# A mixture-of-scales layer with adapters: the first entry's m made for two rows of W at a time, chunk groups in pairs, rows of x moved in halves

## The chip, the cores and the metric

The kernel runs on one core of a Trainium2 chip. The metric is the device time of one execution in microseconds (us).

## The reference, cut to what matters

x is 8 entries of 512 x 2048 (float32). Each entry has an adapter number a; A has rank 16, and there are 8 experts' scales.

```python
Bx = einsum('bni,bri->bnr', x, B[a])
y = einsum('bnr,bor->bno', Bx, A[a])             # scaling is 1
routing = softmax(y @ gate_w.T)                  # 8 experts, per row
f = y * (routing @ in_channel_scale) @ sign(weight).T * (routing @ out_channel_scale) + bias
out = x + f
```

For one adapter everything between Bx and the output scale is linear in (Bx x routing), 16 x 8 = 128 rows, so `m = g.T @ sign(W).T` (128 x 2048) is made once per adapter and each entry needs only its 128-row product with m.

## The kernel before

W (16 tiles of 128 rows) streams in while ScalarE takes its sign, TensorE transposes it into `sign_w_T`, and VectorE evicts it. In the same prologue TensorE transposes the first entry's x (`transpose_x0`), multiplies it by B (`product_x`), and makes the first m (`first_m`) in 16 parts: four quarters of 512 columns by four quarters of the 16 chunks of the contraction, each chunk twice (high and low part of g). The engines' orders are written out by hand and held together by semaphores. After it, the entries run in order of their adapter, 16 slots of 128 x 512 outputs each. In a slot TensorE makes the output scale and the product with m, transposes two chunks of the next entry's x, and in slots 1, 3, 5 and 7 multiplies a group of four chunks by B; where the next entry has another adapter (3 of the 7), it also makes a share of the next m. ScalarE evicts, VectorE and GpSimd scale and add, and the SyncE queue stores a quarter of the columns and loads that of the next entry but one into its place.

Of the kernel before, what the change touches and what calls it, by code (L numbers as in the profile page):

```python
# [25 lines left out]
def adaln_ffn(nc, x, ids, lora_a, lora_b, weight, bias, gate_w, ics, ocs, out):  # L26
# [18 lines left out]
    XTB = 8  # L45
    assert CQ * CT == P and BW <= CT and XTB == 2 * CQ
# [7 lines left out]
    with ExitStack() as ctx:  # L54
# [116 lines left out]
        stored = [[sem(f"stored{i}_{q}") for q in range(Q - 1)] for i in range(2)]  # L171
        stored_half = [[sem(f"stored{i}_last{h}") for h in range(2)] for i in range(2)]
# [62 lines left out]
        GROUP = {1: 0, 3: 1, 5: 2, 7: 3}  # L235
# [13 lines left out]
        SPLIT = {3: 2, 4: 3, 9: Q, 10: Q + 1, 12: Q + 2, 13: Q + 3}  # L249
# [42 lines left out]
        def _(sp):  # L292
# [6 lines left out]
            def load_x(src, par, q, tiles=slice(0, T)):  # L299
                sp.dma_start(xb[:, par, tiles, q * QW:(q + 1) * QW],  # L300
                             src[:, tiles, q * QW:(q + 1) * QW]).then_inc(x_in[par][q], 16)

# [3 lines left out]
            def load_x_last(src, par):  # L306
                for h in halves:
                    load_x(src, par, Q - 1, h)
# [3 lines left out]
            for w in range(WT):  # L312
                if w == 1:
                    sp.dma_start(brows[:], lora_b.rearrange("a r i -> (a r) i")).then_inc(b_in, 16)
                if w == 3:
                    sp.wait_ge(order_ok, 3)
                    first = entry(x_v, 0)
                if w in X_LOAD and X_LOAD[w] == Q - 1:
                    load_x_last(first, 0)
                elif w in X_LOAD:  # L320
                    load_x(first, 0, X_LOAD[w])
                if w == 4:
                    sp.dma_start(ofull, ocs.rearrange("e (j n) -> (e j) n", n=P)).then_inc(ocs_in, 16)
                if w >= 4:

                    sp.wait_ge(sign_ok, w - 3)
                sp.dma_start(xb[:, 1, w % 4, :], w_v[w]).then_inc(w_in[w % 4], 16)
# [10 lines left out]
            for q in range(Q - 1):  # L338
                load_x(second, 1, q)
            load_x_last(second, 1)  # L340

            def last_block(k, here, q):

                for t in range(T):
                    if q == Q - 1 or t == T - 1:
                        sp.wait_ge(out_ok, k.at(UN, OSB + dve_tiles(T * q + t)))
                        sp.wait_ge(pool_out_ok, pool_tiles(T * q + t))
                    if q == Q - 1:
                        sp.dma_start(here[:, t:t + 1, q * QW:(q + 1) * QW],
                                     xb[:, k.par, t:t + 1, q * QW:(q + 1) * QW]).then_inc(stored_half[k.par][t // 2], 16)  # L350
                if q < Q - 1:
                    sp.dma_start(here[:, :, q * QW:(q + 1) * QW],
                                 xb[:, k.par, :, q * QW:(q + 1) * QW]).then_inc(stored[k.par][q], 16)

            def body(k, ahead, ahead2):
# [3 lines left out]
                for q in range(Q):  # L359
# [3 lines left out]
                    if q == Q - 1:  # L363
                        for h, tiles in enumerate(halves):
                            sp.wait_ge(out_ok, k.at(UN, OSB + T * q + tiles.stop))
                            sp.dma_start(here[:, tiles, q * QW:(q + 1) * QW],
                                         xb[:, k.par, tiles, q * QW:(q + 1) * QW]).then_inc(stored_half[k.par][h], 16)
                        if ahead2:
                            for h, tiles in enumerate(halves):
                                sp.wait_ge(stored_half[k.par][h], k.half(16, 16))  # L370
                                load_x(after, k.par, q, tiles)
                        continue
                    sp.wait_ge(out_ok, k.at(UN, OSB + T * (q + 1)))
                    sp.dma_start(here[:, :, q * QW:(q + 1) * QW],
                                 xb[:, k.par, :, q * QW:(q + 1) * QW]).then_inc(stored[k.par][q], 16)
                    if ahead2:

                        sp.wait_ge(stored[k.par][q], k.half(16, 16))
                        load_x(after, k.par, q)

            entries(body)
            for par in range(2):
                for q in range(Q - 1):
                    sp.wait_ge(stored[par][q], 16 * (NB // 2))
                for h in range(2):

                    sp.wait_ge(stored_half[par][h], 16 * (NB // 2 + (1 if par == 1 else 0)))
# [141 lines left out]
        def _(act):  # L529
# [3 lines left out]
            def evac_x(u, tr, free):  # L533
                act.wait_ge(xtr_done, tr)
                if free is not None:
                    act.wait_ge(bx_done, free)
                nc.scalar.activation(xT[:, u % XTB], psT[:, u % 2, :].rearrange("p (t n) -> p t n", t=T), ACT.Copy).then_inc(xT_ok, 1)  # L537

# [26 lines left out]
            def evac_x0(*chunks):  # L565
                for u in chunks:
                    evac_x(u, u + 1, u // CQ - 1 if u >= XTB else None)

# [27 lines left out]
            evac_x0(0, 1, 2)  # L596
            sign_w(3)
            evac_x0(3)
            first_high(2)
            sign_w(4)  # L600
            first_high(3)
            sign_w(5)
            evac_x0(4, 5)
            sign_w(6)
            evac_x0(6, 7)
            sign_w(7)
# [4 lines left out]
            sign_w(8)  # L611
            evac_x0(8, 9)
            first_high(Q)
            sign_w(9)
            evac_x0(10, 11)
            first_high(Q + 1)
# [3 lines left out]
            sign_w(12)  # L620
            evac_x0(14, 15)
            first_high(Q + 2)
            sign_w(13)
            evac_m0(1)
            first_high(Q + 3)
            sign_w(14)
            evac_acc(Q)
            sign_w(15)
            exps(1)
            evac_m0(2)  # L630
            evac_x(C, C + 1, Q)
            evac_x(C + 1, C + 2, Q)
# [5 lines left out]
            for u in (C + 2, C + 3):  # L638
                evac_x(u, u + 1, Q)

            def body(k, ahead, ahead2):
                new = news[k.k + 1] if ahead else None
                for s in range(UN):
                    q, t = divmod(s, T)
                    if ahead and s == FOLD:
                        evac_acc(k.at(Q, 2 * Q))
                    u = unit(FIRST, s, ahead, ahead2)
                    if u is not None:
                        evac_x(u, k.at(C, C + u + 1), k.at(Q, Q + u // CQ - 1))
# [16 lines left out]
                    if u is not None:  # L666
                        evac_x(u, k.at(C, C + u + 1), k.at(Q, Q + u // CQ - 1))
# [13 lines left out]
        def _(dve):  # L681
# [102 lines left out]
            evac_bt(3)  # L784
            evac_w(1)
            dve.wait_ge(gfold_done, 1)
            V.tensor_copy(folds[:, :, R:BW], psA[:, 0:NA * E].rearrange("p (a e) -> p a e", a=NA)).then_inc(folds_ok, 1)
            g_low(0, 0, 1)
            evac_w(2)
# [53 lines left out]
            for w in range(3, WT):  # L843
# [42 lines left out]
        def _(pe):  # L886
            mm = nc.tensor.matmul

            def transpose_x(u, par, loaded, free):

                if loaded is not None:
                    pe.wait_ge(x_in[par][u // CQ], 2 * loaded if u // CQ == Q - 1 else loaded)
# [7 lines left out]
            def product_x(grp, par, ready):  # L900


                pe.wait_ge(xT_ok, ready)
                for jj in range(CQ):
                    i = mm(psA[jj * CT:(jj + 1) * CT, :], bcur[:, par, grp * CQ + jj, :],  # L905
                           xT[:, (grp * CQ + jj) % XTB].rearrange("p t n -> p (t n)"), start=(grp == 0), stop=(grp == Q - 1))
# [9 lines left out]
            def product_m(q, chunks, par, to=psM[:]):  # L916
                for c in chunks:
                    for part in range(2):
                        i = mm(to, g[:, par, part, c, :], wt8[:, c // 2, c % 2, q * QW:(q + 1) * QW],  # L919
# [73 lines left out]
            transpose_w(2)  # L993
# [9 lines left out]
            def first_m(*parts):  # L1003

                for n in parts:
                    q, t = divmod(n, T)
                    if t == 0:
                        pe.wait_ge(wt_ok, T * (q + 1))
                        if q == 0:
                            pe.wait_ge(bt_ok, 2)  # L1010
                    if q == 0:
                        pe.wait_ge(glow_ok, t + 1)
                    if t == 0 and q >= 2:
                        pe.wait_ge(m_ok, q - 1)
                    i = product_m(q, range(t * CQ, (t + 1) * CQ), 0, psM2[q % 2])
                    if t == T - 1:
                        i.then_inc(m_done, 1)


            pe.wait_ge(bt_ok, Q)  # L1020
            transpose_x0(0, 1, 2, 3)
            transpose_w(3)
            pe.wait_ge(bcur_ok, 3)
            product_x(0, 0, CQ)
            first_m(0)
            transpose_w(4)
            first_m(1)
            transpose_x0(4, 5)
            first_m(2)
            transpose_w(5)  # L1030
            transpose_x0(6, 7)
            transpose_w(6)
            first_m(3)
            product_x(1, 0, 2 * CQ)
            transpose_w(7)
            transpose_x0(8, 9)
            first_m(4)
            transpose_w(8)
            first_m(5)
            transpose_x0(10, 11)  # L1040
            transpose_w(9)
            first_m(6)
            product_x(2, 0, 3 * CQ)
            transpose_w(10)
            transpose_x0(12, 13)
            first_m(7)
            transpose_w(11)
            transpose_x0(14, 15)
            first_m(8)
            transpose_w(12)  # L1050
            first_m(9)
            product_x(3, 0, 4 * CQ)
            transpose_w(13)
            first_m(10)
            transpose_w(14)
            first_m(11)
            fold_tiles(1, 0)
            transpose_w(15)
            first_m(12, 13)
            transpose_x1(0, 1)  # L1060
            first_m(14)
            transpose_pr(2, None, psR0)
            first_m(15)
# [4 lines left out]
            def body(k, ahead, ahead2):  # L1068
# [11 lines left out]
                def slots(new):  # L1080
                    for s in range(UN):
# [14 lines left out]
                        if ahead and s in GROUP:  # L1096
                            if GROUP[s] == 0:
                                pe.wait_ge(bcur_ok, k.at(3, 6))
                            product_x(GROUP[s], 1 - k.par, k.at(C, C + CQ * (GROUP[s] + 1)))
# [51 lines left out]
```

## Time and profile before

| | before |
|---|---|
| median of 3 runs | 406.18 us (405.96 to 406.21) |
| the profiled execution, its own time | 407.55 us |
| its span | 405.7 us |
| busy: TensorE, VectorE, ScalarE, GpSimd | 377.5, 211.7, 213.1, 249.4 us |
| TensorE busy from 60 to 80 us | 19.21 us |
| TensorE busy from 80 to 100 us | 19.86 us |
| TensorE busy from 200 to 300 us | 98.44 us |
| mean granted TensorE clock | 0.996 |
| moved by DMA | 87.99 MB, mean 217 GB/s |

The span is the time between the first and the last instruction of the profiled execution, and all busy times belong to it. Matmuls overlap in the records, so a busy time says that the engine had work, not that it ran at its peak. In the chain of waits a piece's time is what it added to the chain.

### The profile page before, as it was taken

Reading aid. Unit: us, or ns where it says so; the run is one execution under the profiler, and the core shown is the slowest. Engines: PE = TensorE matmul, PEld = TensorE weight load, DVE = VectorE, ACT = ScalarE, POOL = GpSimd, SP = SyncE. Lnnn points to the kernel's source line nnn. Section 1 sums busy time; section 2 is a strip of 40 time slices with the busy share of each in tenths; the row PEclk is TensorE's granted clock in tenths of the full one; section 3 lists DMA queues with packets and bytes.
Section 4 is the critical chain, followed back from the end, with each engine's and each line's share of the span. In section 5 each row is a group of like instructions: output and inputs, shape, how many; then the busy total and the mean of one; then the engine's idle time right before and its main releaser. Section 6 shows DMA issues by size and latency. Waiting matters only on the chain.

```text
span 405.7 us, 6217 instructions
## 1 busy us (share of the span) xinstructions
PE 377.5 (93%) x1998; PEld 198.3 (49%) x1998; DVE 211.7 (52%) x407; ACT 213.1 (53%) x356; POOL 249.4 (61%) x240
## 2 busy tenths in 40 slices
PE   1878899999989999999999999999999999999894
PEld 1745455655545445454545445455555455454341
DVE  4552234156942354356942354356942454456995
ACT  1667885466733334466843334466834234465552
POOL 3351015999999232299899332299899341299263
PEclk9999999999999999999999999999999999999998
DMA  8999996806766253457766263357766264453557
GB/s 263 412 410 411 411 416 214 312 22 238 259 209 209 103 209 112 146 164 244 269 208 208 105 207 116 145 172 242 263 214 206 101 207 132 158 173 135 184 209 259
DMA packets 39150, 87.99 MB, mean 217 GB/s; under 512 B 2874, under 2 KB 4026, under 8 KB 36794
## 3 DMA queue, kind: packets, MB, share of 16 engines
q1 hardware_dynamic: 39082, 87.40, 60.3%
q8 instruction: 20, 0.33, 0.3%
q10 hardware_dynamic: 32, 0.13, 0.1%
q14 instruction: 16, 0.13, 0.1%
HBM read 53.67 MB, written 33.55 MB: 215 GB/s over the span
## 4 chain that ended last, share of the span: by engine, by line
PE 75%; DMA 14%; ACT 5%; issue 2%; DVE 2%; ACTq 1%; SPq 0%; DVEq 0%
PE ps_pre L1112 22%; PE ps_m L919 21%; PE ps_x_T L896 12%; PE ps_p_T L905 7%; DMA x_rows<-in_L_ffn_weight_dram 7%; PE ps_oscale L1110 6%; DMA x_rows<-in_x_dram 3%; DMA out_dram<-x_rows 3%; PE ps_pre L919 3%; ACT scaled L563 2%; ACT scaled L659 2%; PE ps_p_T L913 2%; DMA x_T<-fn_in_channel_scale_dram 1%; DVE ps_pre L873 1%; PE ps_oscale L938 1%
## 5 line engine op out<-in xcount | busy, mean ns | idle before, releaser
L463 POOL TENSOR_TENSOR x_rows<-x_rows,bias_rows 128x512 f32<-128x512 f32 x128 | 158.0, 1274 | 10.9 <-DMA bias_rows<-in_L_ffn_bias_dram 10.9
L873 DVE TENSOR_TENSOR ps_pre<-ps_pre,scaled 128x512 f32<-128x512 f32 x120 | 83.6, 697 | 138.8 <-ACT scaled L659 105.7
L1112 PE MATMUL ps_pre<-m_rows,p_T 128*128 128x512 f32 x256 | 130.9, 592 | 0.4 <-DVE x_rows L864 0.4
L537 ACT ACTIVATE x_T<-ps_x_T 128x512 f32<-128x512 f32 x128 | 74.9, 597 | 97.2 <-PE ps_x_T L896 96.8
L919 PE MATMUL ps_m<-sign_w_T,g_parts 128*128 128x512 fp8e4 x448 | 103.9, 379 | 0.7 <-ACT scaled L659 0.7
L659 ACT ACTIVATE scaled<-ps_oscale 128x512 f32<-128x512 f32 x120 | 71.4, 595 | 36.5 <-PE ps_oscale L1110 36.4
L896 PEld LDWEIGHTS ps_x_T<-ident,x_rows 128*128 128x128 f32 x512 | 59.8, 140 | 57.3 <-issue 32.5
L864 DVE TENSOR_TENSOR x_rows<-ps_pre,x_rows 128x512 f32<-128x512 f32 x120 | 82.8, 690 | 3.2
L489 POOL TENSOR_TENSOR g_parts<-g_full,g_parts 128x512 f16<-128x512 f32 x24 | 27.8, 1159 | 86.7 <-ACT g_parts L531 86.7
L896 PE MATMUL ps_x_T<-ident,x_rows 128*128 128x128 f32 x512 | 76.1, 276 | 2.4 <-DMA x_rows<-in_x_dram 1.8
L919 PEld LDWEIGHTS ps_m<-sign_w_T,g_parts 128*128 128x128 f16 x448 | 42.6, 98 | 58.0 <-issue 14.2
L436 POOL TENSOR_TENSOR g_full<-a_cols,in_scale_entry 128x512 f32<-128x512 f32 x32 | 42.3, 1330 | 29.7 <-DVE g_parts L735 26.2
L1112 PEld LDWEIGHTS ps_pre<-m_rows,p_T 128*128 128x128 f32 x256 | 48.9, 191 | 10.3 <-issue 2.0
L1110 PE MATMUL ps_oscale<-out_scale_stack,r_T 72*128 72x512 bf16 x120 | 45.8, 382 | 1.3 <-ACT scaled L659 0.6
L563 ACT ACTIVATE scaled<-x_rows 128x2048 fp8e4<-128x2048 f32 x16 | 30.5, 1913 | 9.3 <-DMA x_rows<-in_L_ffn_weight_dram 7.4
L905 PE MATMUL ps_p_T<-x_T,bx_logit_weights_now 128*32 128x512 f32 x256 | 34.1, 605 | 0.0
L1110 PEld LDWEIGHTS ps_oscale<-out_scale_stack,r_T 72*128 72x128 bf16 x120 | 12.2, 102 | 26.1 <-ACT scaled L659 16.0
L531 ACT ACTIVATE g_parts<-g_full 128x512 f16<-128x512 f32 x32 | 20.1, 628 | 0.0
L524 POOL TENSOR_TENSOR x_rows<-x_rows,scaled 128x512 f32<-128x512 f32 x8 | 10.2, 1269 | 13.5 <-DVE scaled L873 13.5
L919 PE MATMUL ps_pre<-sign_w_T,g_parts 128*128 128x512 fp8e4 x64 | 15.0, 379 | 0.8 <-DVE sign_w_T L730 0.8
L730 DVE COPY sign_w_T<-ps_oscale 128x1024 f16<-128x1024 f16 x8 | 5.5, 690 | 18.3 <-PE ps_oscale L938 18.3
L730 DVE COPY sign_w_T<-ps_pre 128x1024 f16<-128x1024 f16 x8 | 5.5, 690 | 14.0 <-PE ps_pre L938 14.0
(114 smaller groups left out, 178.4 us busy)
## 6 DMA issues: line engine op xcount, KB each, us to landing
x_rows<-in_x_dram SPq DMA_DIRECT2D x24, 1024.0 KB, 5.2
out_dram<-x_rows SPq DMA_DIRECT2D x24, 1024.0 KB, 4.2
x_rows<-in_L_ffn_weight_dram SPq DMA_DIRECT2D x16, 1024.0 KB, 12.1
x_rows<-in_x_dram SPq DMA_DIRECT2D x16, 512.0 KB, 4.9
out_dram<-x_rows SPq DMA_DIRECT2D x14, 512.0 KB, 6.3
a_cols<-in_L_cond_A_dram SPq DMA_DIRECT2D x1, 1024.0 KB, 6.7
m_rows<-in_L_cond_B_dram SPq DMA_DIRECT2D x1, 1024.0 KB, 10.6
bias_rows<-in_L_ffn_bias_dram SPq DMA_DIRECT2D x1, 1024.0 KB, 9.9
```

The costliest lines, as they stand in the source:

```text
L436: nc.gpsimd.tensor_tensor(gtmp[:, grp % 2].rearrange("p c (r e) -> p c r e", e=E), cols.unsqueeze(3).broadcast_to([P, CQ, R, E]), icsb[:]. ...
L463: nc.gpsimd.tensor_tensor(xs, xs, biasb[:, q * QW:(q + 1) * QW], ALU.add).then_inc(xbias_ok, 1)
L537: nc.scalar.activation(xT[:, u % XTB], psT[:, u % 2, :].rearrange("p (t n) -> p t n", t=T), ACT.Copy).then_inc(xT_ok, 1)
L563: nc.scalar.activation(sgn[:, w % 2, :], xb[:, 1, w % 4, :], ACT.Sign, saturate=False).then_inc(sign_ok, 1)
L659: nc.scalar.activation(scaled[:, s % OSB, :], os_bank(ahead, s), ACT.Copy).then_inc(oscale_ok, 1)
L864: V.tensor_tensor(xs, psPre[:, bank(k, s)], xs, ALU.add).then_inc(out_ok, 1)
L873: V.tensor_tensor(to, pre, by, ALU.mult).then_inc(mul_done, 1)
L896: i = nc.tensor.transpose(psT[:, u % 2, t * P:(t + 1) * P], xb[:, par, t, u * P:(u + 1) * P], ident[:])
L905: i = mm(psA[jj * CT:(jj + 1) * CT, :], bcur[:, par, grp * CQ + jj, :], xT[:, (grp * CQ + jj) % XTB].rearrange("p t n -> p (t n)"), start= ...
L919: i = mm(to, g[:, par, part, c, :], wt8[:, c // 2, c % 2, q * QW:(q + 1) * QW], start=(c == 0 and part == 0), stop=(c == C - 1 and part == 1))
L1110: mm(os_bank(ahead, s), rT[:, k.par, t, :], oparts[:, sl], start=True, stop=True).then_inc(os_done, 1)
L1112: mm(psPre[:, bank(k, s)], pT[:, k.par, t, :], m[:, sl], start=True, stop=True).then_inc(pre_done, 1)
```

## The change

- The first m is made in eight halves of a quarter (256 columns, two rows of W), each in four parts by chunks, so 256 matmuls of 256 columns instead of 128 of 512. `first_m`'s first argument is now the half, the others its parts.
- `product_x` takes eight chunks at a time (two groups of four), in slots 3 and 7, and `x_T` has 12 buffers instead of 8.
- Loads and stores of x go in halves of a quarter (two of the four row tiles).
- The orders of ScalarE, VectorE and TensorE in the prologue are written anew.

```diff
-    XTB = 8
-    assert CQ * CT == P and BW <= CT and XTB == 2 * CQ
+    XTB = 12
+    GQ = 2 * CQ
+    G = C // GQ
+    assert CQ * CT == P and BW <= CT and XTB == GQ + CQ
...
-        stored = [[sem(f"stored{i}_{q}") for q in range(Q - 1)] for i in range(2)]
-        stored_half = [[sem(f"stored{i}_last{h}") for h in range(2)] for i in range(2)]
+        stored = [[[sem(f"stored{i}_{q}_{h}") for h in range(2)] for q in range(Q)] for i in range(2)]
...
-        GROUP = {1: 0, 3: 1, 5: 2, 7: 3}
+        GROUP = {3: 0, 7: 1}
...
-        SPLIT = {3: 2, 4: 3, 9: Q, 10: Q + 1, 12: Q + 2, 13: Q + 3}
+        SPLIT = {2: 2, 3: 3, 9: Q, 10: Q + 1, 12: Q + 2, 13: Q + 3}
...
+            def store_half(dst, par, q, h, tiles):
+                sp.dma_start(dst[:, tiles, q * QW:(q + 1) * QW],
+                             xb[:, par, tiles, q * QW:(q + 1) * QW]).then_inc(stored[par][q][h], 16)
+
+            def load_half(src, par, q, h):
+                sp.dma_start(xb[:, par, halves[h], q * QW:(q + 1) * QW],
+                             src[:, halves[h], q * QW:(q + 1) * QW]).then_inc(x_in[par][q], 16)
+
+            def load_x(src, par, q):
+                for h in range(2):
+                    load_half(src, par, q, h)
...
-                    if q == Q - 1 or t == T - 1:
+                    if q == Q - 1 or t % 2 == 1:
                         sp.wait_ge(out_ok, k.at(UN, OSB + dve_tiles(T * q + t)))
                         sp.wait_ge(pool_out_ok, pool_tiles(T * q + t))
-                    if q == Q - 1:
-                        sp.dma_start(here[:, t:t + 1, q * QW:(q + 1) * QW],
-                                     xb[:, k.par, t:t + 1, q * QW:(q + 1) * QW]).then_inc(stored_half[k.par][t // 2], 16)
-                if q < Q - 1:
-                    sp.dma_start(here[:, :, q * QW:(q + 1) * QW],
-                                 xb[:, k.par, :, q * QW:(q + 1) * QW]).then_inc(stored[k.par][q], 16)
+                        store_half(here, k.par, q, t // 2, slice(t, t + 1) if q == Q - 1 else halves[t // 2])
+
+            def refill(k, after, q, h):
+
+                sp.wait_ge(stored[k.par][q][h], k.half(16, 16))
+                load_half(after, k.par, q, h)
...
+                    for h in range(2):
+                        sp.wait_ge(out_ok, k.at(UN, OSB + T * q + halves[h].stop))
+                        store_half(here, k.par, q, h, halves[h])
+
+                        if ahead2 and (q, h) != (0, 0):
+                            refill(k, after, *((q, 0) if h else (q - 1, 1)))
+                if ahead2:
+                    refill(k, after, Q - 1, 1)
...
-            def evac_x(u, tr, free):
-                act.wait_ge(xtr_done, tr)
-                if free is not None:
-                    act.wait_ge(bx_done, free)
-                nc.scalar.activation(xT[:, u % XTB], psT[:, u % 2, :].rearrange("p (t n) -> p t n", t=T), ACT.Copy).then_inc(xT_ok, 1)
+            def evac_x(e, u):
+
+                n = C * e + u
+                act.wait_ge(xtr_done, n + 1)
+                if n >= XTB:
+
+                    act.wait_ge(bx_done, (n - XTB) // GQ + 1)
+                nc.scalar.activation(xT[:, n % XTB], psT[:, u % 2, :].rearrange("p (t n) -> p t n", t=T), ACT.Copy).then_inc(xT_ok, 1)
...
+            first_high(2)
+            evac_x0(0, 1)
             sign_w(3)
-            evac_x0(3)
-            first_high(2)
+            evac_x0(2, 3)
+            first_high(3)
             sign_w(4)
-            first_high(3)
+            evac_x0(4, 5)
             sign_w(5)
-            evac_x0(4, 5)
+            evac_x0(6, 7)
             sign_w(6)
-            evac_x0(6, 7)
-            sign_w(7)
 
             act.wait_ge(btr_done, Q)
             act.wait_ge(bcur_ok, 6)
             evac_m0(0)
-            sign_w(8)
+            sign_w(7)
             evac_x0(8, 9)
             first_high(Q)
+            evac_x0(10, 11)
+            sign_w(8)
+            first_high(Q + 1)
             sign_w(9)
-            evac_x0(10, 11)
-            first_high(Q + 1)
+            evac_m0(1)
             sign_w(10)
             evac_x0(12, 13)
             sign_w(11)
-            sign_w(12)
             evac_x0(14, 15)
             first_high(Q + 2)
+            sign_w(12)
+            first_high(Q + 3)
             sign_w(13)
-            evac_m0(1)
-            first_high(Q + 3)
+            evac_acc(G)
             sign_w(14)
-            evac_acc(Q)
+            evac_m0(2)
             sign_w(15)
             exps(1)
-            evac_m0(2)
-            evac_x(C, C + 1, Q)
-            evac_x(C + 1, C + 2, Q)
+            evac_x(1, 0)
+            evac_x(1, 1)
 
             nc.scalar.activation(scaled[0:1, 0, 0:1], ident[0:1, 0:1], ACT.Copy).then_inc(oscale_ok, 1)
             act.wait_ge(ostack_in, 16 * K2 // E)
             evac_pr(0, 1, psR0)
             evac_m0(Q - 1)
-            for u in (C + 2, C + 3):
-                evac_x(u, u + 1, Q)
+            for u in (2, 3):
+                evac_x(1, u)
 
...
             evac_bt(3)
+            g_low(0, 0, 1)
             evac_w(1)
             dve.wait_ge(gfold_done, 1)
             V.tensor_copy(folds[:, :, R:BW], psA[:, 0:NA * E].rearrange("p (a e) -> p a e", a=NA)).then_inc(folds_ok, 1)
-            g_low(0, 0, 1)
-            evac_w(2)
             g_low(0, 1, 2)
...
-            for w in range(3, WT):
+            for w in range(2, WT):
                 evac_w(w)
...
-                    pe.wait_ge(x_in[par][u // CQ], 2 * loaded if u // CQ == Q - 1 else loaded)
+                    pe.wait_ge(x_in[par][u // CQ], 2 * loaded)
...
-            def product_x(grp, par, ready):
-
-
-                pe.wait_ge(xT_ok, ready)
-                for jj in range(CQ):
-                    i = mm(psA[jj * CT:(jj + 1) * CT, :], bcur[:, par, grp * CQ + jj, :],
-                           xT[:, (grp * CQ + jj) % XTB].rearrange("p t n -> p (t n)"), start=(grp == 0), stop=(grp == Q - 1))
+            def product_x(e, grp):
+
+                pe.wait_ge(xT_ok, C * e + GQ * (grp + 1))
+                for c in range(GQ * grp, GQ * (grp + 1)):
+                    jj = c % CQ
+                    i = mm(psA[jj * CT:(jj + 1) * CT, :], bcur[:, e % 2, c, :],
+                           xT[:, (C * e + c) % XTB].rearrange("p t n -> p (t n)"), start=(c < CQ), stop=(c >= C - CQ))
                 i.then_inc(bx_done, 1)
...
-            def product_m(q, chunks, par, to=psM[:]):
+            def product_m(q, chunks, par, to=psM[:], cols=slice(0, QW)):
+                sl = slice(q * QW + cols.start, q * QW + cols.stop)
                 for c in chunks:
                     for part in range(2):
-                        i = mm(to, g[:, par, part, c, :], wt8[:, c // 2, c % 2, q * QW:(q + 1) * QW],
+                        i = mm(to[:, cols], g[:, par, part, c, :], wt8[:, c // 2, c % 2, sl],
                                start=(c == 0 and part == 0), stop=(c == C - 1 and part == 1))
                 return i
...
-            transpose_w(2)
...
-            def first_m(*parts):
-
-                for n in parts:
-                    q, t = divmod(n, T)
+            def first_m(n, *parts):
+
+                q, h = divmod(n, 2)
+                for t in parts:
                     if t == 0:
-                        pe.wait_ge(wt_ok, T * (q + 1))
-                        if q == 0:
+                        pe.wait_ge(wt_ok, 2 * (n + 1))
+                        if n == 0:
                             pe.wait_ge(bt_ok, 2)
-                    if q == 0:
+                        if h == 0 and q >= 2:
+                            pe.wait_ge(m_ok, q - 1)
+                    if n == 0:
                         pe.wait_ge(glow_ok, t + 1)
-                    if t == 0 and q >= 2:
-                        pe.wait_ge(m_ok, q - 1)
-                    i = product_m(q, range(t * CQ, (t + 1) * CQ), 0, psM2[q % 2])
-                    if t == T - 1:
+                    i = product_m(q, range(t * CQ, (t + 1) * CQ), 0, psM2[q % 2], slice(h * QW // 2, (h + 1) * QW // 2))
+                    if h == 1 and t == T - 1:
                         i.then_inc(m_done, 1)
 
+            first_m(0, 0)
+            transpose_w(2)
...
             pe.wait_ge(bt_ok, Q)
-            transpose_x0(0, 1, 2, 3)
+            transpose_x0(0, 1)
+            first_m(0, 1)
+            transpose_x0(2, 3)
+            first_m(0, 2)
             transpose_w(3)
+            first_m(0, 3)
+            first_m(1, 0, 1)
+            transpose_w(4)
+            transpose_x0(4, 5)
+            first_m(1, 2)
+            transpose_x0(6, 7)
+            first_m(1, 3)
+            transpose_w(5)
             pe.wait_ge(bcur_ok, 3)
-            product_x(0, 0, CQ)
-            first_m(0)
-            transpose_w(4)
-            first_m(1)
-            transpose_x0(4, 5)
-            first_m(2)
-            transpose_w(5)
-            transpose_x0(6, 7)
+            product_x(0, 0)
+            first_m(2, 0)
             transpose_w(6)
-            first_m(3)
-            product_x(1, 0, 2 * CQ)
+            first_m(2, 1, 2)
             transpose_w(7)
+            first_m(2, 3)
             transpose_x0(8, 9)
-            first_m(4)
+            first_m(3, 0)
+            transpose_x0(10, 11)
+            first_m(3, 1, 2)
             transpose_w(8)
-            first_m(5)
-            transpose_x0(10, 11)
+            first_m(3, 3)
             transpose_w(9)
-            first_m(6)
-            product_x(2, 0, 3 * CQ)
+            first_m(4, 0)
             transpose_w(10)
+            first_m(4, 1, 2)
             transpose_x0(12, 13)
-            first_m(7)
+            first_m(4, 3)
             transpose_w(11)
             transpose_x0(14, 15)
-            first_m(8)
+            first_m(5, 0)
             transpose_w(12)
-            first_m(9)
-            product_x(3, 0, 4 * CQ)
+            product_x(0, 1)
+            first_m(5, 1, 2)
             transpose_w(13)
-            first_m(10)
+            first_m(5, 3)
+            first_m(6, 0)
             transpose_w(14)
-            first_m(11)
             fold_tiles(1, 0)
+            first_m(6, 1, 2)
             transpose_w(15)
-            first_m(12, 13)
+            first_m(6, 3)
             transpose_x1(0, 1)
-            first_m(14)
+            first_m(7, 0, 1)
             transpose_pr(2, None, psR0)
-            first_m(15)
+            first_m(7, 2, 3)
             transpose_x1(2, 3)
...
-                            product_x(GROUP[s], 1 - k.par, k.at(C, C + CQ * (GROUP[s] + 1)))
+                            product_x(k.k + 1, GROUP[s])
```

## Rows read from the trace of the kernel before

**Rows 1.** Windows from 20 to 60 us: stretch, length, busy time by engine, clock, DMA.

```profile
core 0: us, PE busy (x) PEld busy (x) DVE busy (x) ACT busy (x) POOL busy (x), PEclk, DMA share, GB/s
...
20.00:40.00 20.00, 16.31 (x122) 9.34 (x122) 7.93 (x15) 15.26 (x17) 7.33 (x11) 1.00 1.03 410
40.00:60.00 20.00, 18.09 (x134) 10.82 (x135) 5.56 (x9) 16.27 (x17) 2.68 (x2) 1.00 1.02 415
```

**Rows 2.** Chain of waits in the prologue: start us, us, what.

```profile
68.49 3.63 PE ps_pre L919 x16
```

**Rows 3.** Chain of waits, slots 1 and 2 of a later entry.

```profile
171.61 0.99 PE ps_p_T L905 x8
172.61 0.59 PE ps_x_T L896 x4
...
173.41 0.86 PE ps_pre L1112 x2
174.27 0.44 PE ps_x_T L896 x4
...
174.85 0.66 PE ps_x_T L896 x4
```

More of the change, by code:

```diff
@@ L297, in entry @@
                 return dram[bass.ds(b, 1)].rearrange("b p t h -> (b p) t h")
-            def load_x(src, par, q, tiles=slice(0, T)):
-                sp.dma_start(xb[:, par, tiles, q * QW:(q + 1) * QW],
-                             src[:, tiles, q * QW:(q + 1) * QW]).then_inc(x_in[par][q], 16)
             halves = [slice(0, T // 2), slice(T // 2, T)]
-            def load_x_last(src, par):
-                for h in halves:
-                    load_x(src, par, Q - 1, h)
+            def store_half(dst, par, q, h, tiles):
[7 more added lines that the diff above has]
+                    load_half(src, par, q, h)
             sp.dma_start(idrow[:], ids.rearrange("(a b) -> a b", a=1)).then_inc(ids_in, 16)
@@ L317, in _ @@
                     first = entry(x_v, 0)
-                if w in X_LOAD and X_LOAD[w] == Q - 1:
-                    load_x_last(first, 0)
-                elif w in X_LOAD:
+                if w in X_LOAD:
                     load_x(first, 0, X_LOAD[w])
@@ L337, in _ @@
             second = entry(x_v, 1)
-            for q in range(Q - 1):
+            for q in range(Q):
                 load_x(second, 1, q)
-            load_x_last(second, 1)
             def last_block(k, here, q):
                 for t in range(T):
-                    if q == Q - 1 or t == T - 1:
+                    if q == Q - 1 or t % 2 == 1:
                         sp.wait_ge(out_ok, k.at(UN, OSB + dve_tiles(T * q + t)))
                         sp.wait_ge(pool_out_ok, pool_tiles(T * q + t))
-                    if q == Q - 1:
-                        sp.dma_start(here[:, t:t + 1, q * QW:(q + 1) * QW],
-                                     xb[:, k.par, t:t + 1, q * QW:(q + 1) * QW]).then_inc(stored_half[k.par][t // 2], 16)
-                if q < Q - 1:
-                    sp.dma_start(here[:, :, q * QW:(q + 1) * QW],
-                                 xb[:, k.par, :, q * QW:(q + 1) * QW]).then_inc(stored[k.par][q], 16)
+                        store_half(here, k.par, q, t // 2, slice(t, t + 1) if q == Q - 1 else halves[t // 2])
+            def refill(k, after, q, h):
+                sp.wait_ge(stored[k.par][q][h], k.half(16, 16))
+                load_half(after, k.par, q, h)
             def body(k, ahead, ahead2):
@@ L362, in body @@
                         continue
[L363 to L379, printed above, removed]
+                    for h in range(2):
[5 more added lines that the diff above has]
+                    refill(k, after, Q - 1, 1)
             entries(body)
             for par in range(2):
[L383 to L387, printed above, removed]
+                for q in range(Q):
+                    for h in range(2):
+                        more = 1 if par == 1 and q == Q - 1 else 0
+                        sp.wait_ge(stored[par][q][h], 16 * (NB // 2 + more))
         @block.gpsimd
@@ L566, in evac_x0 @@
                 for u in chunks:
-                    evac_x(u, u + 1, u // CQ - 1 if u >= XTB else None)
+                    evac_x(0, u)
             def first_high(n):
@@ L595, in _ @@
             first_high(1)
-            evac_x0(0, 1, 2)
+            first_high(2)
+            evac_x0(0, 1)
             sign_w(3)
-            evac_x0(3)
-            first_high(2)
+            evac_x0(2, 3)
+            first_high(3)
             sign_w(4)
-            first_high(3)
+            evac_x0(4, 5)
             sign_w(5)
-            evac_x0(4, 5)
+            evac_x0(6, 7)
             sign_w(6)
-            evac_x0(6, 7)
-            sign_w(7)
             act.wait_ge(btr_done, Q)
@@ L645, in body @@
                     if ahead and s == FOLD:
-                        evac_acc(k.at(Q, 2 * Q))
+                        evac_acc(k.at(G, 2 * G))
                     u = unit(FIRST, s, ahead, ahead2)
                     if u is not None:
-                        evac_x(u, k.at(C, C + u + 1), k.at(Q, Q + u // CQ - 1))
+                        evac_x(k.k + 1, u)
                     if ahead and s == PTR:
@@ L666, in body @@
                     if u is not None:
-                        evac_x(u, k.at(C, C + u + 1), k.at(Q, Q + u // CQ - 1))
+                        evac_x(k.k + 1, u)
                     if ahead2 and s - 1 in GSLOT:
```

## Prediction

> TensorE bounds the kernel almost everywhere: 98.4 us busy of the 100 from 200 us on (the table above). The exception is the prologue, where it waits for rows of W that the DMA queues and ScalarE's sign bring: idle 3.7 us and 1.9 us in the two stretches from 20 to 60 us, 5.6 us in all [rows 1].
>
> The prologue's m needs four rows of W before a product can start, now two. The work is the same: 16 products of 512 columns took 3.63 us [rows 2], 0.227 us each, so one of 256 columns should take some 0.11 us. Twice as many instructions may add 1 us, an estimate, as each still loads weights. Less m is left behind the last row of W, five eighths of a quarter instead of a whole one, and the gaps before it can be filled. I estimate that a bit over half of the 5.6 us goes, 3.2 us, less 1 us for the smaller products: 2.2 us, all on the path, since entry 0 waits for m.
>
> Pairs of groups: a group's eight matmul passes took 0.99 us and the four transposes behind them 0.59 us, against 0.44 us elsewhere [rows 3]. Two passes of 512 columns over the whole array cost 0.86 us [rows 3], so a group's start costs 0.13 us and its end 0.15 us. Two switches go per entry: 0.56 us times 7 entries, 3.9 us. Some comes back: where no product lies between the transposes of two slots, the second four wait for ScalarE's eviction, start 0.14 us late and take 0.66 us [rows 3]. In slot 5 this is new; I charge 0.15 us per entry, 1.1 us. Net 2.8 us. Halved stores and loads move no bytes and no chain.
>
> Sum: 406.2 - 2.2 - 2.8 = 401.2 us.
>
> The strongest way to a slower end: each slot 5 loses the full 0.36 us (2.5 us) and no switch gains, while the halved products cost 0.05 us each more than half of a whole one in the part where TensorE has no idle time (3 us) and W's order leaves its idle time as it is: 411.7 us.
>
> I predict 401.2 us, 8 in 10 between 398.8 and 404.2 us; faster by over 0.2% 0.89, within 0.2% 0.05, slower 0.06.

## The result, and the profile after

The change made the kernel slower.

| | before | after |
|---|---|---|
| median | 406.18 us (6 runs, 405.96 to 406.44) | 412.21 us (6 runs, 409.01 to 413.65) |
| ratio | 1 | 1.0136 (95%: 1.0111 to 1.0161) |
| own time of the profiled execution | 407.55 us | 413.65 us |
| its span | 405.7 us | 411.8 us |
| entry 0's first product with the output scale begins at | 77.9 us | 89.6 us |
| from there to the end of the span | 327.8 us | 322.2 us |

The two last rows divide the loss: the prologue became 11.8 us longer (77.88 to 89.64), and everything behind it 5.6 us shorter. Both profiled executions took 1.4 us more than their medians, so such parts are those of one execution each and do not add up to the medians.

Windows of the kernel after, in the columns of [rows 1] (stretch, length, busy time by engine, granted TensorE clock, DMA share, GB/s):

```profile
20.00:40.00 20.00, 16.94 (x148) 13.96 (x149) 6.66 (x10) 13.71 (x17) 7.80 (x11) 0.91 1.03 410
40.00:60.00 20.00, 16.02 (x159) 14.00 (x157) 5.60 (x11) 13.79 (x14) 2.68 (x2) 1.00 0.93 365
60.00:80.00 20.00, 15.31 (x136) 10.96 (x136) 7.84 (x18) 10.79 (x11) 12.17 (x10) 0.90 0.52 171
80.00:100.00 20.00, 18.78 (x117) 13.34 (x118) 5.32 (x12) 9.90 (x19) 19.82 (x18) 0.84 0.50 187
```

TensorE's idle time from 20 to 60 us went from 5.6 us [rows 1] to 7.0 us, and from 60 to 80 us from 0.8 to 4.7 us. The clock was 1.00 in all these stretches before. Now it is 0.91, 0.90 and 0.84 in three of them. Summed, (1 - clock) times length is 7.0 us of full-speed time; this is a bound on what the clock cost, as a part of it fell into time in which TensorE was idle.

What ScalarE waited for from 12 to 78 us, first before, then after (reader and tile, what it waited for, us in total, times, longest):

```profile
ACT scaled L563 <- DMA x_rows<-in_L_ffn_weight_dram: 7.4, 4, 2.7
ACT x_T L537 <- PE ps_x_T L896: 5.7, 4, 3.0
```

```profile
ACT x_T L533 <- PE ps_x_T L891: 11.9, 5, 3.0
...
ACT scaled L559 <- DMA x_rows<-in_L_ffn_weight_dram: 1.9, 1, 1.9
```

Before, the longer of these two waits was for rows of W to land: the signs ran at the pace of the loads. After, it is the one for TensorE's transposes of x, and W lies in its buffers meanwhile. ScalarE's timeline shows one such place (start us, us, line, operation, idle time before it and its releaser), first before, then after:

```profile
42.40 1.91 ACT L563 ACTIVATE scaled<-x_rows 128x2048 fp8e4<-128x2048 f32 x1 [2.60 <-DMA x_rows<-in_L_ffn_weight_dram]
...
63.50 1.93 ACT L563 ACTIVATE scaled<-x_rows 128x2048 fp8e4<-128x2048 f32 x1
```

```profile
39.79 1.94 ACT L559 ACTIVATE scaled<-x_rows 128x2048 fp8e4<-128x2048 f32 x1
44.67 1.08 ACT L533 ACTIVATE x_T<-ps_x_T 128x512 f32<-128x512 f32 x2 [2.94 <-PE ps_x_T L891]
45.64 0.63 ACT L524 ACTIVATE g_parts<-g_full 128x512 f16<-128x512 f32 x1
46.42 1.09 ACT L533 ACTIVATE x_T<-ps_x_T 128x512 f32<-128x512 f32 x2
47.39 1.91 ACT L559 ACTIVATE scaled<-x_rows 128x2048 fp8e4<-128x2048 f32 x1
...
72.60 1.91 ACT L559 ACTIVATE scaled<-x_rows 128x2048 fp8e4<-128x2048 f32 x1
```

The L563 and L559 lines are signs of W. The sign at 47.39 is that of row tile 8. In the order of the change it stands behind four evictions of x, whose transposes stand on TensorE behind pieces of m; before, it began at 42.40 us. The first two of these four chunks were transposed on TensorE at 40.41 us before and at 44.03 us after, there right behind a piece of m:

```profile
40.41 1.04 PE L896 MATMUL ps_x_T<-ident,x_rows 128*128 128x128 f32 x8
```

```profile
43.16 1.04 PE L915 MATMUL ps_pre<-sign_w_T,g_parts 128*128 128x256 fp8e4 x8
44.03 1.04 PE L891 MATMUL ps_x_T<-ident,x_rows 128*128 128x128 f32 x8
```

The last sign begins at 72.60 us, before at 63.50. Entry 1's x takes the buffers of W, so its load starts only after the last sign, and the chain of waits of the kernel after goes on:

```profile
72.60 1.92 ACT scaled L559
...
76.07 5.00 DMA x_rows<-in_x_dram
...
81.11 1.97 PE ps_x_T L891 x8
83.08 3.37 PE ps_pre L915 x16
...
87.11 1.75 PE ps_pre L915 x16
```

TensorE sat idle 3.7 us for that load:

```profile
PE ps_x_T L891 <- DMA x_rows<-in_x_dram: 3.7, 1, 3.7
```

Then 16 products of 256 columns took 3.37 us, and 16 more, once the clock was back, 1.75 us. The same chain in a later entry, beside [rows 3]:

```profile
182.53 0.44 PE ps_x_T L891 x4
182.97 0.08 issue
183.05 0.66 PE ps_x_T L891 x4
...
185.22 1.85 PE ps_p_T L900 x16
187.07 0.59 PE ps_x_T L891 x4
...
190.69 0.87 PE ps_x_T L891 x8
```

A pair of groups takes 1.85 us where two groups took 1.98 (twice 0.99), and is followed once by slow transposes (0.59 us) where two groups were twice. At 190.69 are the eight transposes between slots 4 and 5, where a group stood before and none does now: 0.87 us, twice 0.44, so no wait came there. The eight in front of slot 1, where a group also went, took 0.87 us too (at 180.58 us).

### The profile page after: what moved, and what is told of

It reads as the page before. It is cut to its first block, busy times and chain, and to the rows that moved or that the text cites. A ratio compares the mean times of both kernels' runs of the same rounds, so it can differ in the third digit from the quotient of the medians.

```text
span 411.8 us, 6619 instructions
## 1 busy us (share of the span) xinstructions
PE 379.3 (92%) x2126; PEld 216.2 (52%) x2126; DVE 213.1 (52%) x407; ACT 211.9 (51%) x356; POOL 250.2 (61%) x240
## 4 chain that ended last, share of the span: by engine, by line
PE 82%; ACT 8%; issue 3%; DMA 3%; DVE 2%; ACTq 1%; SPq 0%; DVEq 0%
PE ps_pre L1116 24%; PE ps_m L915 23%; PE ps_x_T L891 13%; PE ps_p_T L900 8%; PE ps_oscale L1114 6%; ACT scaled L559 3%; PE ps_pre L915 2%; ACT scaled L655 2%; ACT x_T L533 2%; DMA x_T<-fn_in_channel_scale_dram 1%; PE ps_p_T L908 1%; DMA x_rows<-in_x_dram 1%; PE ps_pre L934 1%; PE ps_p_T L924 1%; PE ps_oscale L934 1%
## 5 line engine op out<-in xcount | busy, mean ns | idle before, releaser
L533 ACT ACTIVATE x_T<-ps_x_T 128x512 f32<-128x512 f32 x128 | 73.7, 597 | 98.3 <-PE ps_x_T L891 97.4
L915 PE MATMUL ps_m<-sign_w_T,g_parts 128*128 128x512 fp8e4 (+1 forms) x512 | 105.9, 356 | 5.1 <-DVE sign_w_T L726 2.9
L891 PEld LDWEIGHTS ps_x_T<-ident,x_rows 128*128 128x128 f32 x512 | 61.5, 143 | 46.3 <-issue 33.2
L915 PEld LDWEIGHTS ps_m<-sign_w_T,g_parts 128*128 128x128 f16 x512 | 49.0, 99 | 60.0 <-issue 16.2
L891 PE MATMUL ps_x_T<-ident,x_rows 128*128 128x128 f32 x512 | 74.5, 278 | 4.2 <-DMA x_rows<-in_x_dram 3.7
L559 ACT ACTIVATE scaled<-x_rows 128x2048 fp8e4<-128x2048 f32 x16 | 30.6, 1913 | 3.9 <-DMA x_rows<-in_L_ffn_weight_dram 1.9
L900 PE MATMUL ps_p_T<-x_T,bx_logit_weights_now 128*32 128x512 f32 x256 | 32.0, 618 | 0.3 <-ACT x_T L533 0.3
L915 PE MATMUL ps_pre<-sign_w_T,g_parts 128*128 128x256 fp8e4 x128 | 17.5, 291 | 0.0
L545 ACT ACTIVATE p_rows<-ps_p_T 128x512 f32<-128x512 f32 x8 | 4.8, 597 | 21.1 <-PE ps_p_T L900 21.1
```

What stands on the lines that cost most here:

```text
L533: nc.scalar.activation(xT[:, n % XTB], psT[:, u % 2, :].rearrange("p (t n) -> p t n", t=T), ACT.Copy).then_inc(xT_ok, 1)
L559: nc.scalar.activation(sgn[:, w % 2, :], xb[:, 1, w % 4, :], ACT.Sign, saturate=False).then_inc(sign_ok, 1)
L891: i = nc.tensor.transpose(psT[:, u % 2, t * P:(t + 1) * P], xb[:, par, t, u * P:(u + 1) * P], ident[:])
L900: i = mm(psA[jj * CT:(jj + 1) * CT, :], bcur[:, e % 2, c, :], xT[:, (C * e + c) % XTB].rearrange("p t n -> p (t n)"), start=(c < CQ), stop ...
L915: i = mm(to[:, cols], g[:, par, part, c, :], wt8[:, c // 2, c % 2, sl], start=(c == 0 and part == 0), stop=(c == C - 1 and part == 1))
```

## Experiments

Each was timed together with the kernel before on one chip: the first four on one (before: 406.43 us), the last two on another (before: 406.09 us). Starts and waits are those of one profiled execution each.

**The prologue put back.** The orders of ScalarE, VectorE and TensorE ahead of entry 0 as before, m in products of 512 columns; pairs, 12 buffers and halves of x stay.

```diff
-            first_m(0, 0)
-            transpose_w(2)
...
+            transpose_w(2)
+            transpose_x0(0, 1, 2, 3)
+            transpose_w(3)
+            first_m(0)
...
+            product_x(0, 0)          # where product_x(1, ...) stood
...
+            product_x(0, 1)          # where product_x(3, ...) stood
```

> The changed kernel with the prologue alone put back: the orders of ScalarE, VectorE and TensorE before entry 0 as they were, m in products of 512 columns; pairs of groups (in the prologue too, where the second and the fourth group stood), 12 buffers and the halves of x stay. Theory, the new order of the prologue costs all of the loss and the rest of the change gains: entry 0 begins at 78 us after the span's start instead of 89.7, its part behind stays at the 322 us that the changed kernel takes, the time is 400 to 401.5 us, the clock has no stretch at half rate between 20 and 90 us. Rival, the pairs or the halves of x cost something in the steady entries that the prologue hides: 406 us or more.

Measured: 402.12 us (402.04 to 403.07), ratio to before 0.9903 (0.9884 to 0.9922). Entry 0 began at 78.2 us, and the part behind it took 322.0 us, both as the theory had it; the time is 0.6 us above its range. The new prologue thus costs 10.1 us of the median (412.21 less 402.12), and the rest of the change is a gain of 4.3 us. One point missed: the clock did fall, to 0.83 in the mean of 20 to 40 us, and entry 0 still began within 0.3 us of where it had. VectorE's new order was put back only together with the others, so what it did by itself is not shown.

**The same, with m in 256 columns.** 16 products of 256 in each place of 8 of 512, a quarter's left half in its first two places and the right half in the last two.

```diff
-                    i = product_m(q, range(t * CQ, (t + 1) * CQ), 0, psM2[q % 2])
+                    h, c = divmod(2 * t * CQ, C)
+                    i = product_m(q, range(c, c + 2 * CQ), 0, psM2[q % 2], slice(h * QW // 2, (h + 1) * QW // 2))
```

> As the run with the prologue put back, but m's products stay at 256 columns, 256 of them instead of 128; at each place where 8 products of 512 stood, 16 of 256 stand, and a quarter still waits for four rows of W. Theory, the width is innocent (8 products of 256 columns took 0.87 us in the chain of waits of the changed kernel, 8 of 512 took 1.73 us before): 0 to 0.6 us above the run with 512 columns. Rival, twice as many products with their weight loads cost TensorE real time where the prologue has no slack: 2 us or more above it.

Measured: 403.86 us (402.90 to 406.04), 1.7 us above the last one: between the two forecasts. In the profiled run entry 0 began at 79.1 us, 0.9 us later; the chain has 16 products of 256 at 1.75 us, against 1.73 us for 8 of 512, so where they follow each other closely the narrower products cost next to nothing. With this order m's second step needs all four parts of g, and TensorE waited 1.4 us for one, which the run with 512 columns did not. The runs at a mean clock of 0.980 to 0.984 took 405.1 to 406.0 us, those at 0.993 and 0.996 402.9 to 403.8. How the 1.7 us divide between width, that wait and the clock stays open; the width can't be the cause of a loss of 10 us.

**ScalarE's signs first.** The kernel after with ScalarE's order alone altered.

```diff
-            evac_x0(0, 1)
             sign_w(3)
+            evac_x0(0, 1)
...
             sign_w(7)
+            sign_w(8)
             evac_x0(8, 9)
             first_high(Q)
+            sign_w(9)
             evac_x0(10, 11)
-            sign_w(8)
             first_high(Q + 1)
-            sign_w(9)
...
```

> The changed kernel with ScalarE's order alone altered: nearly each sign of a row of W is moved ahead of the evictions of x that stood before it, so that only the sign's two buffers hold it. TensorE's order, m's width, pairs and halves stay. Theory, the loss is ScalarE's queue (a sign waits behind evictions whose transposes stand behind pieces of m on TensorE): the sign of the last row of W begins at 64 to 67 us instead of 72.6, entry 0 at 80 to 83 us, the time is 402 to 406 us. Rival, TensorE's own order or its clock holds the prologue whatever ScalarE does: the last sign at 71 us or later, 410 us or more.

Measured: 406.36 us (404.32 to 408.98), 5.9 us less than the change. The last sign began at 66.2 us instead of 72.6, entry 0 at 84.5 instead of 89.6 (later than expected, and the time 0.4 us above its range; the profiled execution was 2.0 us above the median, 408.33 us). ScalarE again waits for W where it can (four times, 5.1 us instead of 1.9), from 12 to 78 us:

```profile
ACT x_T L533 <- PE ps_x_T L891: 9.2, 5, 3.9
ACT scaled L559 <- DMA x_rows<-in_L_ffn_weight_dram: 5.1, 4, 1.8
```

The rival, that TensorE's own order holds the prologue whatever ScalarE does, falls. What is left shows in its chain of waits: the load of entry 1's x (TensorE waited 3.1 us for it) and the slow clock behind it. TensorE also waited 3.2 us for a part of g from VectorE (1.5 us in the kernel after, no such wait before).

```profile
69.69 5.76 DMA x_rows<-in_x_dram
75.46 0.04 issue
75.50 1.97 PE ps_x_T L891 x8
77.47 3.41 PE ps_pre L915 x16
```

**Entry 1's first transposes behind the rest of m.** The kernel after, with this alone (ScalarE's evictions of the two chunks moved with their transposes, behind its last eviction of m):

```diff
             first_m(6, 3)
-            transpose_x1(0, 1)
             first_m(7, 0, 1)
             transpose_pr(2, None, psR0)
             first_m(7, 2, 3)
-            transpose_x1(2, 3)
+            transpose_x1(0, 1, 2, 3)
```

> The changed kernel with one thing moved: the transposes of entry 1's first two chunks of x, for which TensorE waited 3.7 us idle and then ran at half clock to 86 us, now stand behind the rest of m (and their evictions on ScalarE behind the last eviction of m). Theory A, this wait and the half clock behind it are a part of the loss, some 4 to 5 us: 407 to 408.5 us. Theory B, the late signs of W alone set the end of the prologue and this wait only overlaps with it: 411 us or more. If the half clock were all of the loss, the time would be near 401 us.

Measured: 407.69 us (405.35 to 408.65), 4.5 us less than the change. TensorE no longer waits for the load, and the stretch from 80 to 90 us runs at a clock of 1.00. Theory A holds.

**Pairs of groups alone**, with 12 buffers, on the kernel before: loads and stores of x in whole quarters (the last in halves), as before.

```diff
-        GROUP = {1: 0, 3: 1, 5: 2, 7: 3}
+        GROUP = {3: 0, 7: 1}
```

> The kernel before with the pairs of groups and the 12 buffers alone: prologue order and m as before, loads and stores of x in whole quarters (the last in halves) as before. The part from entry 0 to the end took 327.8 us before and 322.0 us with pairs and halves of x. Theory A, the pairs give all but the idle time that TensorE spent waiting for loads of x in the steady entries before (1.8 us): that part takes 323.5 to 324.5 us and the time is 403.5 to 404.5 us. Theory B, the pairs give only the 2.8 us that I predicted, the halves the rest: 325 us and 405 us.

Measured: 406.74 us (405.76 to 407.13), ratio 1.0013 (1.0000 to 1.0025): no gain, so both theories missed. Entry 0 began at 78.4 us, the part behind it took 326.4 us. TensorE waited 3.5 us for loads of x in the steady entries (1.8 us before, none with halves). Its chain of waits says why:

```profile
105.39 0.69 DVE x_rows L870
...
106.24 5.54 DMA out_dram<-x_rows
...
111.94 6.52 DMA x_rows<-in_x_dram
...
118.50 0.66 PE ps_x_T L902 x4
```

The last output of a quarter releases a store of 1 MB, the store's end releases the load of 1 MB into the same place, and that releases transposes: 12 us in which no faster TensorE helps. The chain before has the same pieces (6.87 and 6.58 us from 106.07 us on).

The pairs themselves did shorten the entries. The transposes of the routing, once per entry, mark the steps from one entry to the next. Of the seven steps, the four without a new m took 140.2 us before, 138.3 with the pairs alone and 138.4 with pairs and halves; one of them ran from 162.29 to 198.75 us before and from 161.67 to 197.54 us here. The three with a new m, in which the waits for loads lie, took 164.4, 164.9 and 160.7 us. So the gain of the pairs is 1.9 us in four entries, an estimate of 3.3 us in seven, and in the entries with a new m the waits ate it.

**Both edits of the new prologue**, the signs first and entry 1's transposes late, on the kernel after:

> The changed kernel with both earlier edits: ScalarE's signs of W moved ahead of evictions of x, and entry 1's first transposes behind the rest of m. m stays in halves of 256 columns in TensorE's new order. Each alone took 4.5 to 6 us off. Theory, the two are separate waits: entry 0 begins at 79 to 81 us and the time is 401.5 to 404 us. Rival, with early signs the wait for entry 1's x is hidden anyway or its edit only moves the idle time: the same 406 us as with the signs alone.

Measured: 404.19 us (401.64 to 406.21). Together they take 8.0 us off the change, more than either and less than their sum of 10.4, so they are two waits that overlap in part. The time is 0.2 us above the range. The profiled run is the fastest of them (401.64 us); in it entry 0 began at 77.8 us, earlier than expected, and the last sign at 63.7 us. ScalarE waited 1.8 us for transposes of x there and 7.0 us for rows of W. So mended, the prologue in halves is level with the old one in that run. In the median it is 2.1 us behind the old prologue with products of 512 columns (402.12 us), and, across the two chips, 0.3 us behind the old prologue with products of 256 (403.86 us).

## Why the prediction was wrong

It said 401.2 us (398.8 to 404.2), faster with 0.89; measured were 412.2 us.

**The main cause: the new order of the prologue.** With the old prologue put back under the rest of the change the kernel took 402.1 us, so the new prologue alone costs 10.1 us. It puts pieces of m ahead of transposes of x on TensorE, and signs of W behind evictions of x on ScalarE. Each engine went through its work in the order written, so the two waited for each other: ScalarE waited 11.9 us for transposes of x (5.7 before) while W waited for its sign. The last sign began at 72.6 us instead of 63.5. With the signs alone moved ahead in ScalarE's order the kernel took 406.4 us, 5.9 us less. The load of the next entry's x takes W's place in memory, so it came late as well, and TensorE stood idle 3.7 us for it and then ran for some 6 us at half clock. With the transposes of that x alone moved behind the rest of m it took 407.7 us, 4.5 us less. With both edits, 404.2 us: the two account for 8.0 of the 10.1 us, and ScalarE's waits for transposes of x were down to 1.8 us.

The other 2.1 us are open in part. With the old order, but m in products of 256 columns, the kernel took 403.9 us, 1.7 us more than with 512. So most of the rest may go with the division of m, whatever the order; in both of these kernels TensorE waited some 1.4 us for a part of g, and how much of it is that wait, the width or the clock is not shown.

The clock is a part of this loss. It fell three times in the profiled execution of the change. The falls behind 60 us followed idle stretches of 2.1 us (for a sign of W) and 3.7 us (for x), which the order had made. The one from 20 to 40 us is no mark of the new order: with the old prologue under the same change the clock in that stretch was 0.83, and entry 0 still began at 78.2 us. The clock also goes with the spread of the changed kernel's runs: the one at a mean clock of 0.993 took 409.0 us, one at 0.982 413.7 us, and (1 - clock) times span is 2.9 and 7.4 us. So even where the clock fell least, the new prologue cost some 7 us against the 402.1.

**The step that failed** is the one on the prologue: that the gaps before W's last row can be filled, and that a bit over half of 5.6 us of idle time, 3.2 us, would go. It took TensorE's idle time as room for any work that is ready. It did not follow what else stands in that queue: each piece of m that was moved forward delayed a transpose that ScalarE awaits before its next sign. TensorE's idle time from 20 to 60 us grew to 7.0 us. With the signs first and the late transposes both put right, the new prologue started entry 0 at 77.8 us in its fastest run, against 77.9 before: even without those waits nothing was won over the old order. TensorE's idle time from 20 to 60 us was 4.2 us there, so 1.4 us of the gaps were filled, but the last sign began at 63.7 us (63.5 before), and what followed it up to entry 0 took 14.1 us (14.4 before). So filled gaps did not bring the end of the prologue nearer while the signs came no earlier. A likely reason for that, argued and not tested, is that rows of W can't arrive faster, as the loads before already ran at 410 GB/s up to 60 us and ScalarE again waited 7.0 us for them.

**The narrower products:** 1 us was charged for twice as many. 16 of 256 columns took 1.75 us and 8 of 512 took 1.73 us, so by these rows the 128 pairs cost some 0.3 us. In the whole kernel the old order with 256 columns took 1.7 us more than with 512, of which a wait for g and the clock are a part that was not told apart; so this term is settled only to between 0.3 and 1.7 us. The Trainium skill (TensorE: Matmul & The Clock Gate, section "Wait — 56ns, not 53.3ns?") states a start-to-start time of N / 2.4 GHz plus about 2.5 ns at the full clock, which gives, as an estimate, 109 ns for 256 columns and 216 ns for 512; this trace agrees (1.75 us / 16 = 109 ns, 1.73 us / 8 = 216 ns).

**The pairs of groups:** the mechanism held. 3.9 us were forecast from 0.28 us for each switch taken away, and 2.8 us after a charge of 1.1 us for a wait in slot 5, which did not come (its eight transposes took 0.87 us, twice 0.44). With the old prologue, pairs and halves of x the part of the span behind entry 0's start fell from 327.8 to 322.0 us; less the 1.8 us that TensorE waited for x before, that is 4.0 us. The four steps between entries in which no new m is made became 1.9 us shorter, with the pairs alone and with the halves as well, which makes some 3.3 us in seven (an estimate). So the net term was too small by 0.5 to 1.2 us.

**The halved stores and loads:** "move no bytes and no chain" put this term at nothing, and that was wrong. With the pairs alone, x in whole quarters, the kernel took 406.7 us, no faster than before; with the halves as well 402.1 us. TensorE was not held by itself alone: a quarter's store (5.5 us) and the load behind it (6.5 us) form a chain that releases transposes of the next entry but one. A faster TensorE waits longer at its end (3.5 us instead of 1.8). In halves that wait is gone. The halves without the pairs were not run, so what they would give alone is open. Pairs and halves together gained 4.3 us in the median, where 2.8 us were forecast.

The strongest way named to a slower end gave 411.7 us, close to what was measured, but by 3 us for the products and 2.5 us for slot 5. The products cost at most 1.7 us and slot 5 nothing, so that nearness is chance.

## What to carry to other kernels

Idle time on one engine of a hand-ordered prologue is not free room: before work is moved into it, go through what stands behind that place in the queue, which other engine awaits it, and what that engine has queued behind its wait. Where a stream sets the pace (here rows of W through ScalarE's sign), keep its instructions first in every queue, and check after the edit that the engine still waits for the stream and not for its neighbour. A small idle time of a busy engine on a transfer (here 1.8 us in 300) can mark a second chain of nearly equal length: look at that chain before counting on a gain on the engine alone, and change both together.

## What the runs showed of the hardware

The granted TensorE clock of the kernel after in two windows (columns as above), the wait for entry 1's x and what came behind it:

```profile
77.00:81.00 4.00, 0.41 (x4) 0.12 (x2) 2.94 (x15) 0.18 (x1) 4.00 (x4) 0.81 0.97 316
81.00:87.00 6.00, 5.89 (x33) 4.90 (x34) 0.00 (x0) 1.28 (x3) 6.00 (x6) 0.56 1.03 385
```

The clock fell from full (2.4 GHz) to half (1.2 GHz) in the course of the idle stretch and stayed there for most of the 6 us of dense work behind it. So behind an idle stretch of 3.7 us TensorE lost some 2.6 us more (0.44 times 6), and the 16 products there took 3.37 us instead of 1.75. The Trainium skill (TensorE: Matmul & The Clock Gate, section "What's actually happening") states that the default state is throttled and that activity releases the throttle, with 1.2 GHz when idle and 2.4 GHz when busy; the two levels agree with these rows. The fall is not the same in each run of one program: the six runs of the kernel after had mean clocks from 0.982 to 0.993.

The halves of x were not free for the DMA engines: from 90 to 380 us their busy share was 0.53 at 182 GB/s before and 0.61 at 186 GB/s with the old prologue and halves. It cost no time that shows here: the kernel with halves was the faster one.
